# A layernorm, attention-sum and expert FFN sandwich: the last batch in two halves of its queries, and the projection copied by VectorE

**Profiler page.** One profiled execution on the slowest core, in us unless ns is written; L12 is line 12 of the kernel. 1 busy time (PEld: TensorE's weight loads), 2 busy tenths in 40 slices (PEclk: granted clock), 3 DMA queues, 4 the chain that ended last, 5 costly groups with the idle time before them and its releaser, 6 DMA issues.

```text
span 563.4 us, 8775 instructions
## 1 busy us (share of the span) xinstructions
PE 521.5 (93%) x2723; PEld 412.7 (73%) x2723; DVE 450.2 (80%) x965; ACT 463.6 (82%) x1254; POOL 327.4 (58%) x494
## 2 busy tenths in 40 slices
PE   8989987999999999999999999999999988899786
PEld 6636554678886888678977888688867776578575
DVE  4598979978999799978997899879997689645243
ACT  2599979999999998999999999999899979771321
POOL 8793046118942896089816893289608861586133
PEclk9999979999999999999999999999999989799999
DMA  6592533063314314233505322431323340010002
GB/s 231 160 255 64 150 76 74 2 150 75 76 37 118 86 42 132 65 87 76 150 2 149 77 70 81 122 83 41 94 65 86 75 114 0 1 37 1 2 0 76
DMA packets 22166, 46.19 MB, mean 82 GB/s; under 512 B 5109, under 2 KB 13429, under 8 KB 21496
## 3 DMA queue, kind: packets, MB, share of 16 engines
q1 hardware_dynamic: 21432, 44.51, 29.9%
q10 hardware_dynamic: 432, 0.59, 0.3%
q0 software_dynamic: 256, 0.52, 0.3%
HBM read 7.85 MB, written 4.19 MB: 21 GB/s over the span
## 4 chain that ended last, share of the span: by engine, by line
PE 58%; ACT 15%; DVE 14%; POOL 6%; SPq 2%; DMA 2%; issue 2%; POOLq 0%; ACTq 0%; DVEq 0%
PE pu L178 31%; PE ps L204 12%; ACT ps L445 11%; DVE nmax L638 7%; PE pu L253 4%; PE pu L209 3%; PE pu L296 2%; PE ps L178 2%; DVE qk L652 2%; SPq L1038 2%; DVE st L668 2%; DMA stack<-qk 1%; ACT y L536 1%; POOL vo L930 1%; POOL inter L941 1%
## 5 line engine op out<-in xcount | busy, mean ns | idle before, releaser
L638 DVE TENSOR_REDUCE nmax<-ps 128x1 f32<-128x512 f32 x512 | 320.0, 680 | 52.0 <-PE ps L204 50.0
L445 ACT ACTIVATE ps<-ps,nmax 128x512 f32<-128x512 f32 x512 | 344.4, 693 | 9.2 <-DVE nmax L638 8.7
L204 PE MATMUL ps<-stack 128*128 128x512 f32 x512 | 174.4, 415 | 15.0 <-ACT ps L445 13.3
L204 PEld LDWEIGHTS ps<-stack 128*128 128x128 f32 x512 | 92.5, 191 | 48.8 <-ACT ps L445 31.5
L445 ACT ACTIVATION_READ_ACCUMULATOR ps<-ps,nmax 128x1 f32 x512 | 122.5, 239 | 0.0
L178 PE MATMUL pu<-wo_r,inter 128*128 128x256 f32 x696 | 93.2, 285 | 0.2 <-ACT y L536 0.2
L178 PE MATMUL pu<-yT,wi_r 128*128 128x512 f32 x348 | 92.2, 401 | 0.0
L178 PEld LDWEIGHTS pu<-wo_r,inter 128*128 128x128 f32 x696 | 89.4, 190 | 3.4 <-ACT y L536 0.7
L178 PEld LDWEIGHTS pu<-yT,wi_r 128*128 128x128 f32 x348 | 66.1, 192 | 14.8
L907 POOL TENSOR_TENSOR ml<-gs,g 128x128 f32<-128x128 f32 x8 | 3.3, 414 | 109.2 <-DVE g L755 109.2
L941 POOL TENSOR_TENSOR inter<-y,inter 128x1024 fp32r<-128x1024 f32 x26 | 62.1, 2388 | 2.1
(11 more groups left out here) (139 smaller groups left out, 660.8 us busy)
## 6 DMA issues: line engine op xcount, KB each, us to landing
stack<-qk SPq DMA_DIRECT2D x248, 128.0 KB, 2.5
xb<-in_x SPq DMA_DIRECT2D x7, 512.0 KB, 3.7
out_y<-xb SPq DMA_DIRECT2D x7, 512.0 KB, 3.4
xb<-in_wo SPq DMA_DIRECT2D x1, 1024.0 KB, 7.9
vo<-in_wi SPq DMA_DIRECT2D x2, 512.0 KB, 6.8
xb<-in_x SPq DMA_DIRECT2D x4, 128.0 KB, 4.2
oT<-in_wqk ACTq DMA_DIRECT2D x1, 512.0 KB, 4.2
stack<-qk SPq DMA_DIRECT2D x8, 64.0 KB, 2.2
```

The lines of the kernel that those rows point to most:

```text
L204: e.matmul(ps[i % NS][:], st[:, 1 - p, c, t * 128:(t + 1) * 128], st[:, 2, c, :], start=True, stop=True).then_inc(scored, 1)
L445: e.activation(ps[i % NS][:], ps[i % NS][:], ACT.Exp, bias=nmax[:, i % 8:i % 8 + 1], accum_out=ssum[:, b % 2, t, h:h + 1]).then_inc(exped, 1)
L638: e.tensor_reduce(nmax[:, i % 8:i % 8 + 1], ps[i % NS][:], AX_X, ALU.max, negate=True).then_inc(maxed, 1)
```

**Timings so far.**

| what | value |
|---|---|
| median of 3 runs | 563.38 us |
| the profiled execution's own time | 565.56 us |
| its span | 563.4 us, mean granted clock 0.983 |
| PE busy | 521.5 us (93%) |
| ACT, DVE, POOL busy | 463.6, 450.2, 327.4 us (82%, 80%, 58%) |
| chain that ended last | PE 58%, ACT 15%, DVE 14%, POOL 6% |
| last exponential ends | 501.2 us |

**Task.**

```python
def attn(x):                                  # the sum over keys leaves v of the query's own row
    q, k, v = split((x @ w_in.T + b_in).reshape(b, l, 16, -1), 3, axis=-1)
    att = softmax(einsum('blhd,bmhd->blmh', q, k) / 4, axis=2)
    return einsum('blmh,blhd->blhd', att, v).reshape(b, l, d) @ w_out.T + b_out
def ffn(x):
    top1 = argmax(softmax(x @ gate_W.T + gate_b))
    base = x @ wi_W.T + wi_b
    for i in range(8):                        # only the expert of the token counts
        inter = relu(base + (x @ lora_A[i].T) @ lora_B[i].T)
        out += (top1 == i) * (inter @ wo_W.T + wo_b)
    return out
x = x + layernorm(attn(layernorm(x)))
x = x + layernorm(ffn(layernorm(x)))
```

**Patch.** The last batch's pairs are put in another order: all heads for queries 0 to 255, then all heads for queries 256 to 511 (the stacked pieces of one head group are brought in once more for it). After each half come the ratio, the scaling of v, the transposes, projection, norms, gate, mask and f1 of that half's 256 columns, with functions of their own; the transposed y of the last batch goes to the buffer of xnT, and f2 of a tile waits for its half of f1 only. In every batch the copy of the projection into y moves from ScalarE to VectorE. The slots in which the engines do the pieces are new in all batches.

```diff
+        yT_last = xnT
...
+        def place(g):
+
+
+            b, n = divmod(g, PAIRS)
+            if b < B - 1:
+                return g // 8, n % 8 // 4, n % 4
+            h, i, c, t = n // 16, n % 16 // 4, n % 4 // 2, n % 2
+            return 4 * b + h + i, c, 2 * h + t
+
+        def cols(h):
+            return slice(256 * h, 256 * h + 256)
+
+        def parts(bank):
+            return bank[:].rearrange("p (c l) -> p c l", c=2)
...
+            def o_half(h):
+                b = B - 1
+                turn_half("oT", vo[:, b % 2], b, h, oT_here, oT_ps, (scaled, 4 * b + 2 * h + 2))
+
+            def y_half(h):
+                b = B - 1
+                turn_half("yT", y, b, h, yT_low, yT_ps, (normed[2], 4 * b + 2 * h + 2))
...
+            def f1_half(h, i):
+                b = B - 1
+                bank = banks[take(("f1", b, h, i), f1_low, 4 * h + i + 1)]
+                for n in range(2):
+                    f = 2 * i + n
+                    o = bank[:, cols(n)]
+                    three(o, lambda a, c: wi_r[:, a, c, f * 128:(f + 1) * 128],
+                          lambda a, c: yT_last[:, a, c, cols(h)], (0, 1), True, False)
+                    if f == 0:
+                        e.wait_ge(lt_here, b + h + 1)
+                    p = e.matmul(o, lb_r[:, f * 128:(f + 1) * 128], lt_r[:, cols(h)], start=False, stop=True)
+                p.then_inc(f1_ps, 1)
...
-                if t == 0:
-                    e.wait_ge(f1_low, 8 * (B - LAST))
+                if t % 2 == 0:
+                    e.wait_ge(f1_low, 4 * (t // 2) + 4)
...
@@ TensorE, batches 0 to 6, before and after @@
-                f1(b - 2, 7), slot(0), o_t(b - 1, 0), o_t(b - 1, 1), f2(b - 2, 0, 0)
-                slot(1), project(b - 1, 0)
-                slot(2), project(b - 1, 1)
-                slot(3), project(b - 1, 2)
-                slot(4), project(b - 1, 3), f2(b - 2, 0, 1)
-                slot(5)
-                slot(6), f2(b - 2, 1, 0)
-                slot(7), f2(b - 2, 1, 1)
-                slot(8), x_t(b + 1, 0), f2(b - 2, 2, 0)
-                slot(9), x_t(b + 1, 1)
-                slot(10), f2(b - 2, 2, 1)
-                slot(11), f2(b - 2, 3, 0)
-                slot(12), f2(b - 2, 3, 1), q_k(b + 1, 0)
-                slot(13)
-                slot(14), q_k(b + 1, 2)
-                slot(15), q_k(b + 1, 1)
-                slot(16), y_t(b - 1, 0), y_t(b - 1, 1), q_k(b + 1, 3)
-                slot(17)
-                slot(18), gate(b - 1), value(b + 1, 0)
-                slot(19), gate_t(b - 1), value(b + 1, 1)
-                slot(20), value(b + 1, 2)
+                f1(b - 2, 7), slot(0)
+                slot(1), o_t(b - 1, 0), o_t(b - 1, 1), f2(b - 2, 0, 0)
+                slot(2), project(b - 1, 0)
+                slot(3), project(b - 1, 1)
+                slot(4), project(b - 1, 2)
+                slot(5), f2(b - 2, 0, 1)
+                slot(6)
+                slot(7), project(b - 1, 3), f2(b - 2, 1, 0), f2(b - 2, 1, 1)
+                slot(8)
...
@@ TensorE, last batch, after @@
+            slot(15), gate(b - 1)
+            slot(16), f2(b - 2, 3, 0), gate_t(b - 1), o_half(0), f2(b - 2, 3, 1)
+            slot(17)
+            slot(18), project(b, 0), project(b, 1), masked_t(b - 1)
+            slot(19), f1(b - 1, 0)
+            slot(20), f1(b - 1, 1)
             slot(21)
-            slot(22)
-            slot(23), masked_t(b - 1), f1(b - 1, 0)
-            slot(24), f1(b - 1, 1)
-            slot(25), f1(b - 1, 2)
-            slot(26), f1(b - 1, 3)
+            slot(22), f1(b - 1, 2)
+            slot(23)
+            slot(24), f1(b - 1, 3)
+            slot(25)
+            slot(26), f1(b - 1, 4)
             slot(27)
             slot(28)
-            slot(29)
-            slot(30), f1(b - 1, 4), f1(b - 1, 5), f1(b - 1, 6), more_banks(), f1(b - 1, 7), o_t(b, 0), o_t(b, 1)
-            slot(31), f2(b - 1, 0, 0), project(b, 0), project(b, 1), project(b, 2), project(b, 3)
-            f2(b - 1, 0, 1), f2(b - 1, 1, 0), f2(b - 1, 1, 1), f2(b - 1, 2, 0), f2(b - 1, 2, 1), y_t(b, 0)
-            y_t(b, 1), gate(b), gate_t(b), f2(b - 1, 3, 0), f2(b - 1, 3, 1), masked_t(b), f1(b, 0), f1(b, 1)
-            f1(b, 2), f1(b, 3), f1(b, 4), f1(b, 5), f1(b, 6), f1(b, 7), f2_last(0), f2_last(1), f2_last(2)
-            f2_last(3)
+            slot(29), f1(b - 1, 5), f1(b - 1, 6), y_half(0), f1(b - 1, 7), f2(b - 1, 0, 0)
+            slot(30), o_half(1), gate_half(0)
+            slot(31), project(b, 2), project(b, 3), gate_t_half(0), f2(b - 1, 0, 1), f2(b - 1, 1, 0)
+            f2(b - 1, 1, 1), more_banks(), f2(b - 1, 2, 0), f2(b - 1, 2, 1), f2(b - 1, 3, 0), y_half(1)
+            masked_t_half(0), f2(b - 1, 3, 1), gate_half(1), f1_half(0, 0), gate_t_half(1), f1_half(0, 1)
+            f1_half(0, 2), f1_half(0, 3), masked_t_half(1), f1_half(1, 0), f1_half(1, 1), f2_last(0)
+            f1_half(1, 2), f1_half(1, 3), f2_last(1), f2_last(2), f2_last(3)
...
@@ ScalarE @@
-            def project(b, u):
-                if here(b):
-                    e.wait_ge(y_ps, 2 * b + u + 1)
-                    n = b - 1 if b < B - 1 else b - 2
-                    if n >= 0:
-
-                        e.wait_ge(f1_pool_low, 4 * n + 3)
-                    e.activation(flat(y[:, 2 * u:2 * u + 2, :]), bank_of["y", b, u][:], ACT.Copy).then_inc(y_here, 1)
...
@@ VectorE @@
+            def project(b, u):
+                if here(b):
+                    e.wait_ge(y_ps, 2 * b + u + 1)
+                    n = b - 1 if b < B - 1 else b - 2
+                    if n >= 0:
+
+                        e.wait_ge(f1_pool_low, 4 * n + 3)
+                    e.tensor_copy(flat(y[:, 2 * u:2 * u + 2, :]), bank_of["y", b, u][:]).then_inc(y_here, 1)
...
+            def ratio_half(h):
+                b, ts = B - 1, slice(2 * h, 2 * h + 2)
+                e.wait_ge(exped, 2 * PAIRS * b + PAIRS * (h + 1))
+                e.wait_ge(scaled, 4 * b)
+                e.reciprocal(srec[:, ts], ssum[:, b % 2, ts]).then_inc(ratioed, 1)
+                e.wait_ge(ratioed, 2 * (b + h) + 1)
+                e.tensor_tensor(sone[:, ts], ssum[:, b % 2, ts], srec[:, ts], ALU.mult).then_inc(ratioed, 1)
...
@@ VectorE, batches 0 to 6, after @@
+                slot(4), project(b - 1, 0)
+                slot(5)
+                slot(6), y_stats(b - 1, HALVES[0])
+                slot(7), project(b - 1, 1)
+                slot(8), y_stats(b - 1, HALVES[1]), sum_stats(b - 1, HALVES[0])
...
@@ VectorE, last batch, after @@
+            slot(13), y2_stats(b - 2, HALVES[0]), y_t(b - 1, 0)
+            slot(14), y_t(b - 1, 1)
+            slot(15), ratio_half(0)
+            slot(16)
+            slot(17), gate_1(b - 1), gate_2(b - 1), gate_3(b - 1), y2_stats(b - 2, HALVES[1])
             slot(18)
             slot(19)
-            slot(20)
-            slot(21), gate_1(b - 1)
-            slot(22), gate_2(b - 1), gate_3(b - 1)
+            slot(20), project(b, 0)
+            slot(21), y_stats(b, HALVES[0])
+            slot(22)
             slot(23)
-            slot(24), y2_stats(b - 2, HALVES[1])
+            slot(24)
             slot(25)
-            slot(26)
+            slot(26), sum_stats(b, HALVES[0])
             slot(27)
             slot(28)
             slot(29)
-            slot(30), ratio(b)
-            slot(31), y_stats(b, HALVES[0]), y_stats(b, HALVES[1]), norm(1, 1, y, y, b, HALVES[0])
-            add(1, y, b, HALVES[0]), norm(1, 1, y, y, b, HALVES[1]), sum_stats(b, HALVES[0])
-            add(1, y, b, HALVES[1]), sum_stats(b, HALVES[1]), norm(2, 1, y, xb[:, b % XB], b, HALVES[0])
-            norm(2, 1, y, xb[:, b % XB], b, HALVES[1]), y_t(b, 0), y_t(b, 1), gate_1(b), gate_2(b), gate_3(b)
-            f1(b, 0), f1(b, 1), f1(b, 2), y2_stats(b - 1, HALVES[0]), f1(b, 3), f1(b, 4), f1(b, 5)
-            y2_stats(b - 1, HALVES[1]), f1(b, 6), f1(b, 7), last_stats(0), last_stats(1)
-            norm(3, 2, y2, y2, b, (0,)), last_stats(2), add(3, y2, b, (0,)), norm(3, 2, y2, y2, b, (1,))
-            norm(3, 2, y2, y2, b, (2,)), add(3, y2, b, (1,)), last_stats(3), add(3, y2, b, (2,))
-            norm(3, 2, y2, y2, b, (3,)), add(3, y2, b, (3,))
+            slot(30), y_half(0), ratio_half(1), project(b, 1), y_stats(b, HALVES[1]), gate_half(1, 0)
+            gate_half(2, 0), norm(1, 1, y, y, b, HALVES[1]), gate_half(3, 0), add(1, y, b, HALVES[1])
+            sum_stats(b, HALVES[1]), norm(2, 1, y, xb[:, b % XB], b, HALVES[1]), y_half(1), slot(31)
+            gate_half(1, 1), f1_half(0, 0), gate_half(2, 1), gate_half(3, 1), y2_stats(b - 1, HALVES[0])
+            y2_stats(b - 1, HALVES[1]), f1_half(0, 1), f1_half(0, 2), f1_half(0, 3), last_stats(0)
+            f1_half(1, 0), f1_half(1, 1), norm(3, 2, y2, y2, b, (0,)), f1_half(1, 2), f1_half(1, 3)
+            last_stats(1), add(3, y2, b, (0,)), norm(3, 2, y2, y2, b, (1,)), last_stats(2), add(3, y2, b, (1,))
```

(208 more changed lines are left out.)

183 lines of the change are left out of this document (86 added, 97 removed).

**After the run.** The edit saved 2.7% of the run time.

| | before | after |
|---|---|---|
| median | 563.68 us (562.56 to 564.41, 4 runs) | 549.02 us (545.87 to 550.33, 4 runs) |
| ratio | | 0.9733, 95% interval 0.9688 to 0.9779 |
| profiled execution's own time, its span | 565.56, 563.4 us | 549.36, 547.6 us |
| mean granted clock of that span | 0.983 | 0.976 |

The kernel is 14.7 us faster.

The account below looks back on a forecast made before the run. The prediction took TensorE to bound the kernel. It summed 5 us after the last exponential, 2 under the last scores and 1 for all batches to 8 us off 563.4, giving 555.4 us, range 549.5 to 560.5.

Parts of the forecast that it names:

- TensorE bounds a steady batch: In a steady batch, TensorE was taken as the limit, busy 62.78 of 64 us at the full clock.
- Moving the copies to VectorE takes nothing off the limit: In each batch, moving two 607 ns copies from ScalarE levels it with VectorE but takes nothing off TensorE.
- 1 us for all batches together: Over all batches, the new slots were allowed 1 us in sum, of either sign but likelier a gain.
- I count 5 of the 7.2 us as won: After the last exponential, halves cover the serial chain's waits, winning 5 of TensorE's 7.2 us of idle time.
- Halving a matmul costs nothing: In the last batch's halves, matmuls take 0.235 us at 512 columns and 0.118 us at 256, so work stays equal.
- the term for the last scores: Under the last scores, 9 us or so of moved matmuls fill idle time and hold the clock up, winning 2 us.
- The last 5.6 us stay: At the kernel's end, eviction, norm and store of the last tile keep their 5.6 us.
- The way to a slower kernel: Half 0's work blocks last scores, VectorE delays steady batches about 1 us each: 566 us; chance of slower 0.06.

**Why the prediction was too small.**

The main cause of the 14.7 us is the last batch in two halves, which is worth 12.4 us: with the new loop and the old last batch the kernel took 561.45 us, with the halves 549.02 us; with the halves as the only change it took 551.21 us, 12.0 us less than the kernel before. Half 0 has its projection, norms and y under the scores, half 1 has its chain covered by f2 of batch 6 and f1 of half 0. Three kernels divide it. The new slots of the last batch without the halves earned nothing at the end (562.06 us in all; 119.0 us from the end of batch 6's scores to the last matmul, against 118.8 us). Both halves, started only after the scores, brought that stretch to 111.8 us and the time to 555.01 us. The head start of half 0 under the scores brought it to 105.5 us. The first of these three steps is not clean: with the new slots and no halves TensorE waited 3.0 us for the scaling of v, with f2 of batch 6 still to do, and an order without that wait was not tried. The last step, 6.0 us in the medians, changes only when the pieces of half 0 run.

- TensorE bounds a steady batch: right. It is busy 59.78 of 61.0 us before and 59.16 of 59.67 us after. (The 64 us from which the prediction read it are longer than a batch.)
- Moving the copies to VectorE takes nothing off the limit: right. With the copies of batches 0 to 5 back on ScalarE the steady batch took 59.6 us and the kernel 547.69 us. In the new slots the copy took 691 ns on VectorE and 689 ns on ScalarE, against 607 ns on ScalarE in the old slots. The Trainium skill, "VectorE: DVE Perf Modes", section "Why PSUM operands drop a tier", says that a float32 operand in PSUM holds VectorE to its basic rate; no run here has the same copy from another memory to compare.
- "1 us for all batches together": the mechanism was missed and the size is the difference of two larger ones. The new slots take 1.34 us off each of five steady batches, 6.7 us, and the loop in all is worth only 2.2 us (551.21 us with the old loop, 549.02 us with the new) because batch 1 gives about 4 us back in the profiled execution.
- "I count 5 of the 7.2 us as won" of TensorE's idle time behind the last exponential: right. It fell from 7.23 to 1.30 us, by 5.9 us.
- Halving a matmul costs nothing: no run priced it by itself, and no sign of a cost shows. From the end of batch 6's scores to the last matmul TensorE is busy for 103.85 us before, of which about 5.0 us are owed to the low clock (an estimate from 62.06 us at 0.92), and for 99.01 us with the halves, at full clock.
- The failed step is the term for the last scores. The prediction moved some 9 us of matmuls under them, saw "at most 2.7 us of idle and some 3 us of slow clock" there, and wrote "I count 2 of them, since the scores also get longer". Measured, this term is 7.3 us: 2.5 us of TensorE's idle time (7.68 to 5.17 us) and 4.8 us of its busy time, with the granted clock at 1.00 instead of 0.92. The scores' stretch became 3.1 us shorter, not longer, and only 4.3 us of work left the part behind it. The room was there in the trace: the whole stretch had 7.7 us of idle time and 5.0 us of lost clock (an estimate, 62.1 us at 0.92). The prediction looked at 14 us of it alone, found 0.76 there, and then discounted what it found for a lengthening that did not come. The clock's share varies between executions: 1.00 under the last scores in three of the four other kernels with halves and 0.97 in one, 0.94 and 0.97 in the two others without.
- The last 5.6 us stay: right, 5.5 us before and 5.8 us after, behind the last matmul.
- The way to a slower kernel: its mechanism did not occur. The prediction had 566 us if the pieces of half 0 blocked the scores and VectorE with the copies delayed every steady batch. TensorE's waits at the projection of half 0 and the transposes of its y come to 0.6 us (0.4 and 0.2 us), ScalarE idles 5.6 us under the last scores instead of 9.4 us, and the steady batches are shorter. What did cost time lay elsewhere, in batch 1.

The give-back in batch 1 is for the most part a clock effect that the slots set off. In batch 1 no f2 exists yet, so between the pairs TensorE has little to do. The new slots spread batch 0's projection over more pairs, and from 90 to 110 us TensorE does 46 matmuls, with single waits of up to 1.9 us for ScalarE; its granted clock in that stretch is 0.66, so part of it runs at the lower of its two levels, 1.2 of 2.4 GHz. VectorE's waits for scores in that batch are 7.8 us, against 5.5 us with the old slots. With batch 1 alone in the old slots and its copies on ScalarE that clock is 1.00, the batch takes 58.2 us instead of 63.3, and the kernel 543.74 us; about 4 us of these 5.3 us remain against the kernel that has the new slots with its copies on ScalarE (547.69 us). The size of the loss is partly chance: with the new slots batch 1 took 63.2 to 63.3 us at a clock of 0.84 in three executions and 60.4 to 60.5 us at 0.89 to 0.92 in two, with the old slots 57.3 to 59.2 us at 0.94 to 0.97 in three. What in the order lowers the clock is not shown: TensorE idles 7.6 us in the batch with the old slots and 7.7 us with the new. The Trainium skill, "TensorE: Matmul & The Clock Gate", section "A second HAM failure mode: psum-queue depth-cycling", describes a bf16 kernel whose matmul groups cycle through PSUM banks with frequent short idles between them and whose clock swings for it. The trace here agrees as far as it goes: the clock is 0.84 in batch 1, where such idles are frequent, and 1.00 in the steady batches, where TensorE idles 0.5 us.

What stays open: of the 1.34 us of a steady batch 0.7 us is idle time of TensorE (1.22 to 0.51 us), and 0.6 us is busy time of the same 332 matmuls (59.78 to 59.16 us). The sum was shown to come from the slots, but which of the moved pieces does it was not tried. Why the clock of single executions differs (0.976 to 0.985 in the changed kernel) was not tried either.

**What to carry to other kernels.**

Where a pipeline ends in one long serial chain, cut the last unit so that the chain of one part runs under the work of the other: in the one order tried, filling the limiting engine earlier did not help while the chain started at the same point (119.0 against 118.8 us here). When the worth of such a move is estimated, take the idle time and the lost clock of the whole stretch that receives the work, not of its last microseconds. That room is an upper bound: here it was 12.7 us, of which 7.3 us were won, nearly all of the clock's part and a third of the idle time. A slot table tuned for the steady batches should be checked against the first batches, where part of the filling does not exist: here one batch with its old slots and its copies on ScalarE was worth another 5.3 us.

**What the runs showed of the hardware.**

A lower clock of TensorE passed into the time in full although TensorE had slack. Two kernels with the same instructions in batch 1 (the new loop, with the old last batch and with its new slots but no halves) show it: in the one execution the clock of that batch is 0.89, TensorE is busy for 52.88 us and the batch takes 60.54 us; in the other it is 0.84, 55.57 us and 63.21 us. TensorE is busy for 2.7 us more and the batch is 2.7 us longer, even though TensorE idles 7.7 us in either. In the changed kernel no cost of the smaller matmuls shows: 99.0 us of TensorE's work at the end at full clock, where about 98.9 us of full-speed work (an estimate, 103.85 less 5.0) stood before.

Moving the 512-column copies between engines (two a batch) changed nothing in the length of a steady batch, 59.6 us with them on ScalarE and 59.7 us on VectorE, although VectorE is busy for 91 to 93% and ScalarE for 94 to 96% of it. The same copy on ScalarE took 607 ns in the slots of before and 689 ns in the new ones.
